# A delta-rule scan on eight cores: adding the state's update with VectorE instead of TensorE and ScalarE

**Profile.** One profiled execution on the slowest core, in us unless ns is written; L12 is line 12 of the kernel. 1 busy time (PEld: TensorE's weight loads), 2 busy tenths in 40 slices (PEclk: granted clock), 3 DMA queues, 4 the chain that ended last, 5 costly groups with the idle time before them and its releaser, 6 DMA issues. The chain is left out here.

```text
span 1449.4 us, 17240 instructions; the slowest of 8 cores (1393.8 to 1449.4 us)
## 1 busy us (share of the span) xinstructions
PE 1174.3 (81%) x4549; PEld 698.1 (48%) x4592; DVE 979.0 (68%) x3220; ACT 668.8 (46%) x1730; POOL 575.9 (40%) x667
## 2 busy tenths in 40 slices
PE   2677676799994688889888888898788888648998
PEld 1232232588883144445455554545445545316484
DVE  6999898577674575675587766656877886874100
ACT  8999885466662333333344443333443443313000
POOL 0000000455551741552355344455786696631000
PEclk9777877799997687797799998666997997958888
DMA  3322121157885111111011220101112101008100
GB/s 116 120 84 83 55 80 42 53 183 202 212 225 146 43 66 56 40 37 66 30 67 37 73 74 30 44 30 44 62 42 74 44 31 44 1 1 357 67 0 14
DMA packets 57007, 111.46 MB, mean 77 GB/s; under 512 B 4576, under 2 KB 37696, under 8 KB 52560
## 3 DMA queue, kind: packets, MB, share of 16 engines
q1 hardware_dynamic: 54896, 92.02, 19.4%
q10 hardware_dynamic: 2016, 18.35, 4.3%
HBM read 83.83 MB, written 26.53 MB: 76 GB/s over the span
## 5 line engine op out<-in xcount | busy, mean ns | idle before, releaser
L1263 DVE TENSOR_TENSOR sc_pC<-sc_tmp,sc_pC 128x56 f32<-128x56 f32 (+6 forms) x896 | 162.6, 193 | 13.4
L1239 DVE TENSOR_TENSOR sc_pC<-sc_zt,sc_pC 128x128 f32<-128x128 f32 (+5 forms) x126 | 51.6, 409 | 177.0 <-PE sc_pC L1037 168.5
L1256 DVE TENSOR_TENSOR sc_tmp<-sc_G,sc_pC 128x56 f32<-128x56 f32 (+6 forms) x896 | 157.2, 185 | 12.6
L1075 PE MATMUL sc_pW<-sc_busy 128*128 128x512 bf16 x439 | 132.1, 434 | 26.6 <-DVE sc_S L1326 20.8
L1152 ACT ACTIVATE sc_X<-sc_pX,sc_mask 64x16 f32<-64x16 f32 (+4 forms) x768 | 138.1, 274 | 28.2 <-PE sc_pX L994 27.3
L933 POOL TENSOR_TENSOR sc_S<-sc_S,sc_Ab 128x1024 f32<-128x1024 f32 x28 | 66.3, 2368 | 202.2 <-PE sc_pZ L1020 169.7
L306 ACT ACTIVATE f_lev<-f_m,f_half_of,f_less 128x1024 uint16<-128x1024 int32 (+2 forms) x102 | 137.3, 1455 | 13.6 <-PE f_po L266 6.9
L257 PE MATMUL f_pgu<-f_xnT,f_lev 128*128 128x512 f32 (+1 forms) x176 | 106.3, 772 | 44.2 <-DVE f_lev L363 44.2
L505 POOL TENSOR_TENSOR pr_wl<-ab_w,pr_wh 128x512 fp32r<-128x512 f32 x80 | 103.2, 1301 | 84.8 <-ACT pr_wh L551 84.8
L628 DVE SCALAR_TENSOR_TENSOR pr_y<-pr_pp,pr_cw,pr_y 128x511 f32<-128x511 f32 (+1 forms) x144 | 94.8, 660 | 50.8 <-ACT pr_y L578 47.4
L1037 PE MATMUL sc_pC<-sc_X,sc_wS 64*128 64x128 f32 (+4 forms) x192 | 62.7, 411 | 67.6 <-ACT sc_wS L1194 67.6
(11 more groups left out here) (176 smaller groups left out, 2459.4 us busy)
## 6 DMA issues: line engine op xcount, KB each, us to landing
ab_w<-in_W ACTq DMA_DIRECT2D x14, 1280.0 KB, 6.9
sc_Ab<-al_d SPq DMA_DIRECT2D x14, 1024.0 KB, 4.5
sc_b<-b_d SPq DMA_DIRECT2D x16, 512.0 KB, 5.7
f_idx<-in_idx SPq DMA_DIRECT2D x15, 512.0 KB, 4.2
ou_gu<-gu_d SPq DMA_DIRECT2D x1, 5504.0 KB, 32.9
gu_d<-f_lev SPq DMA_DIRECT2D x10, 512.0 KB, 3.0
k_d<-pr_k SPq DMA_DIRECT2D x4, 1024.0 KB, 5.7
v_d<-pr_v SPq DMA_DIRECT2D x4, 1024.0 KB, 7.5
```

The lines of the kernel that those rows point to most:

```text
L1075: pe.matmul(pW[:, :], busy[:, 0:P], busy[:, :], start=True, stop=True)
L1256: dve.tensor_tensor(tmp[g][:, :, 0:m], f, solved(g, c, j)[:, :, s:s + 1].broadcast_to([P, HG, m]), ALU.mult).then_inc(chain[g], 1)
L1263: dve.tensor_tensor(rb, tmp[g][:, :, 0:m], rb, ALU.add).then_inc(chain[g], 1)
```

**Starting point.**

- median of 3 runs: 1453.28 us (1441.68 to 1492.1)
- profiled execution: time, span of its slowest core: 1451.32 us, 1449.4 us
- spans of its 8 cores: 1393.8 to 1449.4 us, mean granted TensorE clock 0.891 to 0.841
- TensorE matmuls busy: 1174.3 us, 81%
- VectorE busy: 979.0 us, 68%
- ScalarE busy: 668.8 us, 46%
- GpSimd busy: 575.9 us, 40%
- scan, 510 to 1306 us: TensorE, VectorE, ScalarE, GpSimd busy: 662.8, 566.9, 299.9, 434.7 us
- granted clock, 660 to 760, 760 to 880, 880 to 1000, 1000 to 1120 us: 0.86, 0.98, 0.68, 0.92

**Task.**

```python
x = x + 0.5 * ffn(layernorm(x), lut, gate_idx, up_idx, down_idx)
x = x + attention(layernorm(x), Wq, Wk, Wv, Wa, ...)
x = x + 0.5 * ffn(layernorm(x), ...)

def step(S, inp):                      # inside attention, for 16 heads of 128 x 128
    q_t, k_t, v_t, a_t, b_t = inp
    sk = jnp.einsum('ndq,nq->nd', S, k_t)
    err = sk - v_t
    S = S * a_t[:, :, None] - (b_t[:, None] * err)[:, :, None] * k_t[:, None, :]
    o_t = jnp.einsum('ndq,nq->nd', S, q_t)
    return (S, o_t)
```

**Change tried.** TensorE no longer copies the old state into the PSUM bank by a matmul with the identity: the bank takes the outer products alone. ScalarE no longer copies the sum back. VectorE reads the bank and adds it to the rows of `S` in place; the wait for the decay goes from TensorE to VectorE. The additions stand at fixed places in VectorE's order: those of phase 7 in the first half of block 0 of the next stretch, those of phase 0 in the second half of block 0, of phase 1 in the first half of block 1, of phase 2 in the second half of block 1, one after another from slot 2 on (`between(j, half, 2)` is the slot between the third `mult` of the half and its `add`).

```diff
--- before.py
+++ after.py
@@ -1062,11 +1062,9 @@
                 else:
                     pe.wait_ge(s_sum[g], ROWS * c + i - 1)
                 at = slice(SUP * i, SUP * (i + 1))
-                pe.wait_ge(s_dec[g], c + 1)
-                pe.matmul(u_bank(i), ident[:, :], S[g][:, i::TILE, :], start=True, stop=False)
                 for t in range(TG):
                     last = pe.matmul(u_bank(i)[:, t * D:(t + 1) * D], kS[c % 2][at, g * TG + t, :], wF[g][at, t, :],
-                                     start=False, stop=(t == TG - 1))
+                                     start=True, stop=True)
                 last.then_inc(u_mm[g], 1)
 
             def stay_busy(n):
@@ -1168,10 +1166,6 @@
                 masked(XF[g][:, :, 0:Q, :].rearrange("p t i (n s) -> p t i n s", n=TILE),
                        pX[:, 0:TG * Q * P].rearrange("p (t i n s) -> p t i n s", t=TG, i=Q, n=TILE), mask_t, x_out)
 
-            def copy_state(c, g, i):
-                act.wait_ge(u_mm[g], ROWS * c + i + 1)
-                act.activation(S[g][:, i::TILE, :], u_bank(i).rearrange("p (t d) -> p t d", d=D), ACT.Copy).then_inc(s_sum[g], 1)
-
             act.wait_ge(consts, CONSTS)
             act.wait_ge(cleared, CLEARED)
             order_k(0)
@@ -1203,8 +1197,6 @@
                         copy_G(m)
                     if p == 0 and more:
                         copy_decays(c)
-                    for u in updates(c, p):
-                        copy_state(*u)
                     if more and p in (4, 5):
                         copy_k(c + 1, p - 4)
                     if more and p in (1, 3):
@@ -1317,6 +1309,14 @@
                 dve.tensor_tensor(ov, ov, Gq[u][:, :, QROW[s]:QROW[s + 1]].rearrange("p j (n t) -> p j n t", n=N),
                                   ALU.add).then_inc(o_step, 1)
 
+            def add_update(c, g, i):
+
+                if i == 0:
+                    dve.wait_ge(s_dec[g], c + 1)
+                dve.wait_ge(u_mm[g], ROWS * c + i + 1)
+                rows_ = S[g][:, i::TILE, :]
+                dve.tensor_tensor(rows_, u_bank(i).rearrange("p (t d) -> p t d", d=D), rows_, ALU.add).then_inc(s_sum[g], 1)
+
             dve.memset(busy[:, :], 1.0).then_inc(cleared, 1)
             dve.memset(z0[:, :, :], 0.0).then_inc(cleared, 1)
             for u in range(2):
@@ -1344,6 +1344,9 @@
                     put(more, (3, phase, 3), carry_super, c, g)
                 for i in range(BLK - 1):
                     put(more, (3, "second", 2 + min(i, 4)), k_pairs, c + 1, i)
+                for p, key in ((7, (0, "first")), (0, (0, "second")), (1, (1, "first")), (2, (1, "second"))):
+                    for i, u in enumerate(updates(c - 1, p) if p >= XS else updates(c, p)):
+                        put(True, (*key, 2 + i), add_update, *u)
                 for i in range(BLK):
                     put(c > 0 and is_q(c - 1), (1 + i // 4, "second", 1 + i % 4), o_add, c - 1, i)
                 return w
```

**Estimate beforehand.** The prediction took the scan to be bound by a loop between VectorE (solving) and TensorE (correcting). Its sum, 14 x (0.72 x 2.7 - 0.28 x 3.5), gave 13 us lost net; it forecast 1466 us, between 1432 and 1503.

**Effect.** New time over old: 1.0414, so slower.

| | |
|---|---|
| before | 1469.57 us, median of 4 runs |
| after | 1510.6 us, median of 4 runs (1501.0 to 1572.61) |
| ratio after / before | 1.0414, 95% interval 1.0258 to 1.057: slower |
| profiled execution after | 1505.69 us; span of its slowest core 1504.0 us |
| spans of its 8 cores | 1474.2 to 1504.0 us, granted clock 0.775 to 0.797 |

What follows compares the result with a forecast made beforehand.

Steps and rivals of the forecast that it cites:

- VectorE would stand some 5 us at an addition: First half of block 1: VectorE reaches an addition near 950.5 us, TensorE starts that group's updates only at 955.98.
- solving and correcting would become serial: In the scan, VectorE does the rest of its half block after standing, instead of during its wait for a correction.
- 48 us of new work on VectorE: In the scan, 112 additions with one operand in PSUM, 0.43 us each, 48 us in all.
- the 28% of the scan at half clock: Share of the scan taken to run at half clock, from a mean clock near 0.86; it weights the net sum.
- -3.5 us at half clock and at +2.7 us at full clock: Per scan stretch: 3 to 4 us won at half clock, 2 to 3 us lost at full clock, more where output additions follow.
- 1 us (13 / 14): Net loss over the scan's 14 stretches: 14 x (0.72 x 2.7 - 0.28 x 3.5) = 13 us.
- TensorE's removed matmuls are worth about 0.6 us each at full clock and 1.15 at half: Scan updates: TensorE's saving per update without identity matmuls, about 0.6 us at full clock, 1.15 us at half.
- The forecast's way to the other side: Scan: TensorE's queue sets the pace, 48 us fits VectorE's 167.6 us idling, two thirds of identity time returns; about 1405 us.

**Why the prediction was right and wrong.**

The main cause of the outcome: the additions stand in VectorE's order ahead of work that does not need them, and each waits there until TensorE has reached its update. VectorE idled 169.7 us for updates after the change. With those waits alone put into the kernel before, and nothing else, it took 1.0758 times as long, against 1.0414 for the whole change; with the additions moved about half a block later, and nothing else, the changed kernel came back to 1.0083, and the idling to 5.4 us. The Trainium skill, "PSUM — Partial Sum Buffer", section "Engine vs sequencer instructions", says that the queues of ScalarE, VectorE and GpSimd are strictly first in, first out; the trace agrees, with 4.35 us in which VectorE had sums and products of its own chain left to do behind one addition that waited.

Much of the price is paid through TensorE's clock, which fell from 0.855 to 0.73 in the scan. Both parts of the change lower it. VectorE's waits alone took it from 0.855 to 0.78. With the additions half a block later, taking the identity matmuls off TensorE took it from 0.845 to 0.735.

The scan as a sum, each term from a run against the kernel before or after: the waits alone +112.3 us (919.1 less 806.8), idle additions alone +15.0 us, the identity matmuls removed -79.3 us (864.6, less the 943.9 us of the changed kernel with these matmuls put back on constant data), together +48.0 us. Measured were +57.8 us. Each term holds what the clock did in its run; the terms were taken in different orders of work and need not add up exactly, but they come near.

Point by point:

- The forecast said that VectorE would stand some 5 us at an addition, and that solving and correcting would become serial: right. One such wait in the timeline after is 4.35 us, the longest 9.3 us, and TensorE's own wait for solved blocks rose from 12.1 to 77.8 us. The waits alone, put into the kernel before, cost 8.0 us for each of 14 stretches (112.3 / 14), what the clock lost by them included.
- It put 48 us of new work on VectorE: right in size (47.1 us), and right that this isn't the main price. Additions that wait for nothing, put alone into the kernel before, lengthened the scan by 15 us.
- The step that failed is the clock. The forecast took the 28% of the scan at half clock from the kernel before, as if the change left it alone, and entered no term for a change of it. After the change the mean clock in the scan was 0.73, which is 54% of the time at half clock ((1 - 0.73) / 0.5), against 29% at 0.855. An estimate of what that costs, from the kernel before alone and with the clock taken as the cause: a straight line through the times of its stretches (1 to 7, and 8 to 13) against their clocks rises by some 20 us from full to half clock. A quarter more of the time at half clock is then 5 us for a stretch, 70 us for 14, where the forecast had nothing.
- It priced a stretch at -3.5 us at half clock and at +2.7 us at full clock. For stretches 1 to 7 the gain at a low clock was larger than that: a median of 54.6 us at a clock under 0.68, against 60.2 to 62.2 us before. The loss at full clock could not be read, since the changed kernel ran none of the stretches 1 to 14 at full clock. All in all the loss was 4.1 us for a stretch (57.8 / 14) where the forecast had 1 us (13 / 14).
- That TensorE's removed matmuls are worth about 0.6 us each at full clock and 1.15 at half: near it in the order of work of the change, 0.71 us each. With the additions later they are worth 17.7 us in all, 0.16 us each: there their removal won 38.1 us in stretches 1 to 7 and cost 26.6 us in stretches 8 to 14.
- The forecast's way to the other side, in which the additions fit into VectorE's idle time and the matmuls' time comes back, about 1405 us: it came about in half of the scan only, and in another order of work. With the additions later, stretches 1 to 7 took 32.9 us less than before (318.7 against 351.6 us), and stretches 8 to 14 took 45.4 us more (403.0 against 357.6 us), at a clock of 0.71 instead of 0.93. Over all, this order was 0.8% over the kernel before, within the noise.

The forecast of 1466 us, within a range to 1503 us, was on the right side and too small.

Does the lower clock cause the loss? Not by itself: with the additions later the clock was 0.735 in the scan, as low as after the change, and the scan took 808.8 us against 864.6 us. Nor does more work on TensorE mend it while the additions stand early: with the matmuls back the clock in the scan was 0.755, and the kernel took 1.0867 times as long as the one before. But the clock is the way by which a part of the waits is paid: by the estimate of 20 us a stretch, the fall from 0.855 to 0.78 with the waits alone is some 42 of their 112.3 us. In stretches 8 to 14 both faults have to go: later additions alone left 403.0 us there (394.9 after the change), the matmuls back alone 433.5 us, both together 376.4 us, against 357.6 us before. What remains there was not traced to a cause.

**What to carry to other kernels.**

An instruction put into an engine's order with a wait for another engine stops all that stands behind it; before pricing its duration, compare the time at which the engine reaches the place with the time at which the other one has done its part, and put it behind a wait that the engine has to make anyway. Where two engines feed each other in turn, such a wait turns overlap into a sequence, on both engines. A sum made with the clock of the profile before holds only if the change leaves that clock alone; here neither the waits nor the removed matmuls did. And read a long loop by its parts: one total of 0.8% over the kernel before was made of 32.9 us won and 45.4 us lost.

**What the runs showed of the hardware.**

- Taking 112 f32 matmuls of 128x256 off TensorE, with little change in its waits (additions later), lowered the granted clock in the scan from 0.845 to 0.735 and shortened the scan by only 17.7 us, though these matmuls kept TensorE busy for 85.4 us in the kernel before (slowest core). In stretches 8 to 14 the kernel with the extra matmuls was the faster one, 376.4 us at a clock of 0.90 against 403.0 us at 0.71. The Trainium skill, "TensorE: Matmul & The Clock Gate", section "The HAM clock gate", says that the throttled clock is the default and that activity releases it; these two clocks agree with it.
- Waiting has the same effect without any work removed: 0.78 instead of 0.855 with VectorE's waits alone.
- In stretches 1 to 7 the kernel before took 42.6 to 48.0 us for a stretch at a clock over 0.98 and 60.2 to 62.2 us at 0.61 to 0.66.
- The addition of 128x256 f32 with one operand in PSUM took a median of 424 ns in place in the changed kernel, and 416 ns into scrap memory.
